# Scan: products with C of four of sixteen states by way of TensorE and ScalarE, six drives on GpSimd

## The chip, the cores and the metric

One Trainium2 chip, one core of it (core 0). The time is the device time of one execution in microseconds; fewer is better. The engines are called PE (TensorE; its weight loads PEld), ACT (ScalarE), DVE (VectorE), POOL (GpSimd) and SP (SyncE, which issues the DMAs).

## The reference, cut to what matters

The program is a chain of layers over 64 sequences: a convolutional tokenizer, a Mamba block with a feed-forward part, a small mixture of experts, an attention layer and a wide mixture of experts. The change touches the recurrence of the Mamba block alone:

```python
def step(h, inp):
    dt_t, B_t, C_t, u_t = inp
    dA = jnp.exp(dt_t[..., None] * A)
    h = dA * h + (dt_t * u_t)[..., None] * B_t[:, None, :]
    y = jnp.einsum('bds,bs->bd', h, C_t)
    return (h, y)
...
y = jnp.swapaxes(ys, 0, 1) + D_param * u
y = y * _silu(z)
return jnp.einsum('ble,de->bld', y, out_proj_w)
```

There are 256 channels (two halves of 128), 16 states and 248 time steps. For every state n the kernel must make a decay exp(dt A_n), a drive dt u B_n, the scan of the two over time, and the product of the state with C_n; the sixteen products are summed with D u. B_n and C_n are rows over time, the same for all channels.

## The kernel before, in words

In the scan everything is f32. `scan` (L774) works through 32 pairs of sequences, one after the other, each with channels on the 128 partitions, two halves k of channels, and 496 columns (two sequences of 248 steps). `all_jobs` (L133) writes out the first and the last pairs and loops over the others, two a turn. Each engine has its own queue in program order; semaphores tie them together. Per pair and state n:

- SP: `refill` (L847) loads row n of the next lap of B and C, broadcast to all partitions, into `bc`, a ring of 8, once POOL's product is done (`parted`). After refill 4 it waits for the gate of the pair before, then loads the pair after next's inputs (`load`, L836) and stores an output.
- ACT: `feed` (L937) writes the decay of each half to a PSUM bank of its own, one bank a half, so it waits until DVE has scanned state n - 1 of that half. After feed(LAST), LAST = 14, `keep_dtu` (L929) copies the next pair's dt u to PSUM (`dtu_ps`, one buffer); after feed(6) `keep_out` (L946).
- DVE: `pair` (L1014) makes drive n + 1 (`make_drive`, L981, from `dtu_ps` and B's row), unless POOL does, and then runs the two scans of state n (`run`, L990); at n = 15 the drive is number 0 of the next pair. After state 2 it gates the pair before (`gate`, L1007), two instructions.
- POOL: `weigh` (L1049) multiplies state n with C's row into `part`; `make_drive` (L1035) makes drives 5, 10 and 15, four states ahead; after n = 8 the dt u of the next pair (`step_times_input`, L1030).
- PE: `add_up` (L886) adds `part` to `y_ps` by matmuls with the identity; at a pair's head the D u matmuls (L913), after the gate of the pair before, and that pair's `project` (L894), eight matmuls.

An f32 matmul is recorded as two passes, each a weight load and a MATMUL; a transpose is one. `state` and `part` are rings of 4 (DEPTH). In the rows below L890 are the add-ups, L901 the projection, L913 the D matmuls, L935 the dtu copies, L943 the decays, L950 the output copy, L987 and L1046 the drives, L1004 the scans, L1011 the gate, L1056 the products with C. Lines beyond belong to later layers: L2162 matmuls and L2173 transposes of the attention, L1375 transposes ahead of the experts, L2404 a copy in the last layer, L662 an exponential before the scan.

## Time and profile before

| what | us |
|---|---|
| median of 3 runs | 4487.67 (4486.27 to 4491.65) |
| profiled execution, its own time | 4490.8 |
| its span, first to last instruction | 4489.0 |
| busy: PE, DVE, ACT, POOL | 3545.3, 3261.1, 1799.9, 2405.6 |
| period of one pair in the scan | 50.03 |

The busy times are over the whole program; the scan is about 1600 us of it, from about 550 to 2150 us, where DVE's share is nine tenths or more in every slice. In the rows, a group gives line, engine, operation, output<-inputs, shapes and count, then busy us and mean ns of one, then idle us of the engine just before, and what ended it. A timeline row gives start, duration, engine, line, and in brackets the idle time before. Merged instructions have one start and one duration together.

### The profile page before, as it was taken

What the parts mean: (1) busy time and instruction counts of PE and PEld (TensorE: products, weight loads), DVE (VectorE), ACT (ScalarE), POOL (GpSimd) and SP (SyncE); (2) the same over time, 40 slices, a digit from 0 to 9 for tenths busy, and PEclk for the clock granted to TensorE, in tenths of its full rate; (3) what the DMA queues carried; (4) which work ended last, traced back from release to release, by engine and by line L of the source; (5) the groups of instructions that cost most, each with busy time, mean ns of one, the idle gap of its engine ahead of it and who ended that gap; (6) DMA issues with size and microseconds to landing.
All of it is one profiled execution on the core that took longest, in us unless ns stands there. A gap on an engine that the chain in (4) does not pass through costs nothing. (4 is left out here: it accounts for less than half of the span.)

```text
span 4489.0 us, 67599 instructions
## 1 busy us (share of the span) xinstructions
PE 3545.3 (79%) x18894; PEld 2399.5 (53%) x18894; DVE 3261.1 (73%) x4548; ACT 1799.9 (40%) x3161; POOL 2405.6 (54%) x1556
## 2 busy tenths in 40 slices
PE   7767775776777677777758559997989949999999
PEld 3433332233322232333327557775768739999998
DVE  5659997999999999999967665555533374444444
ACT  1227764444444444444433335542223333333332
POOL 5436667998899889988967622222210032222222
PEclk8879887998999889988988669998999959999999
DMA  1213335555555555555522210000001120000000
GB/s 54 64 54 137 142 132 193 206 193 191 189 208 196 189 189 209 194 188 189 210 95 78 67 29 22 23 21 19 16 14 33 33 53 11 10 12 9 11 10 10
DMA packets 195521, 438.12 MB, mean 98 GB/s; under 512 B 53736, under 2 KB 115320, under 8 KB 191224
## 3 DMA queue, kind: packets, MB, share of 16 engines
q1 hardware_dynamic: 195448, 437.22, 29.0%
q8 instruction: 37, 0.61, 0.1%
q14 instruction: 36, 0.29, 0.0%
HBM read 357.89 MB, written 79.23 MB: 97 GB/s over the span
## 5 line engine op out<-in xcount | busy, mean ns | idle before, releaser
L1056 POOL TENSOR_TENSOR scan.part<-scan.state,scan.bc 128x992 f32<-128x992 f32 x512 | 1159.3, 2292 | 165.8 <-PE scan.y_ps L890 83.1
L890 PE MATMUL scan.y_ps<-scan.part,keep.ident 128*128 128x496 f32 x2048 | 968.1, 609 | 273.1 <-POOL scan.part L1056 273.1
L943 ACT ACTIVATE scan.decay_ps<-scan.ins,scan.a_neg 128x494 f32<-128x494 f32 x1024 | 689.9, 676 | 870.0 <-DVE scan.state L1004 870.0
L1004 DVE TENSOR_TENSOR_SCAN scan.state<-scan.decay_ps,scan.drive 128x496 f32<-128x496 f32 x832 | 929.7, 1166 | 0.0
L890 PEld LDWEIGHTS scan.y_ps<-scan.part,keep.ident 128*128 128x128 f32 x2048 | 371.5, 195 | 847.8 <-POOL scan.part L1056 532.5
L987 DVE TENSOR_TENSOR scan.drive<-scan.dtu_ps,scan.bc 128x992 f32<-128x992 f32 x416 | 483.6, 1163 | 7.1 <-ACT scan.dtu_ps L935 7.1
L2353 PE MATMUL moe2.y_ps<-moe2.w,moe2.hid 128*128 128x64 f32 x3968 | 473.4, 272 | 0.0
L2353 PEld LDWEIGHTS moe2.y_ps<-moe2.w,moe2.hid 128*128 128x128 f32 x3968 | 462.4, 192 | 12.7 <-issue 10.3
L2465 POOL TENSOR_TENSOR moe2.acc<-moe2.acc,moe2.wy 128x256 f32<-128x256 f32 x217 | 164.1, 756 | 489.6 <-DVE moe2.wy L2424 489.6
L2384 ACT ACTIVATE moe2.hid<-moe2.hid_ps,moe2.b 128x512 f32<-128x512 f32 x248 | 170.4, 687 | 503.3 <-PE moe2.hid_ps L1617 503.3
L1617 PE MATMUL moe2.hid_ps<-moe2.x_top,moe2.w_high 128*128 128x256 bf16 x992 | 271.1, 273 | 19.2 <-DVE moe2.x_low L1581 19.2
L2424 DVE TENSOR_TENSOR moe2.wy<-moe2.y_ps,gate2.weights 128x256 f32<-128x256 f32 x248 | 105.3, 425 | 245.6 <-PE moe2.y_ps L2353 245.6
L2417 DVE TENSOR_SCALAR moe2.hid<-moe2.hid_ps,moe2.b 128x512 f32<-128x512 f32 x248 | 186.0, 750 | 133.9 <-PE moe2.hid_ps L1617 129.3
L913 PE MATMUL scan.y_ps<-scan.ins,scan.d_diag 128*128 128x496 f32 x128 | 114.9, 1052 | 205.9 <-DVE scan.gated L1011 182.8
L1617 PE MATMUL moe2.hid_ps<-moe2.x_top,moe2.w_middle 128*128 128x256 bf16 x992 | 271.1, 273 | 0.0
L1617 PE MATMUL moe2.hid_ps<-moe2.x_low,moe2.w_low 128*128 128x256 bf16 x992 | 271.1, 273 | 0.0
L1046 POOL TENSOR_TENSOR scan.pdrive<-scan.dtu,scan.bc 128x992 f32<-128x992 f32 x96 | 220.1, 2292 | 0.0
L1004 DVE TENSOR_TENSOR_SCAN scan.state<-scan.decay_ps,scan.pdrive 128x496 f32<-128x496 f32 x192 | 216.6, 1168 | 0.0
L325 PE MATMUL tok.taps_ps<-tok.xt,tok.w 128*128 128x506 f32 (+1 forms) x320 | 174.9, 702 | 10.8 <-DMA tok.knobs<-tok_alpha 10.4
L913 PEld LDWEIGHTS scan.y_ps<-scan.ins,scan.d_diag 128*128 128x128 f32 x128 | 36.4, 313 | 262.8 <-issue 255.7
L749 POOL TENSOR_TENSOR min.lost<-min.expo,min.back 128x496 f32<-128x496 f32 x64 | 92.0, 1457 | 151.5 <-DVE min.back L737 151.5
L2259 POOL TENSOR_TENSOR attend.oldb<-attend.old,attend.bo 128x256 f32<-128x256 f32 x31 | 22.6, 729 | 260.2 <-DMA attend.old<-h 260.2
(309 smaller groups left out, 6636.5 us busy)
## 6 DMA issues: line engine op xcount, KB each, us to landing
scan.bc<-rates SPq DMA_DIRECT2D x512, 496.0 KB, 4.2
scan.ins<-spill SPq DMA_DIRECT2D x32, 1488.0 KB, 7.9
spill<-min.kept SPq DMA_DIRECT2D x32, 992.0 KB, 3.8
spill<-min.steps SPq DMA_DIRECT2D x32, 496.0 KB
tok.xt<-xT SPq DMA_DIRECT2D x16, 512.0 KB, 8.5
tokens<-tok.h SPq DMA_DIRECT2D x16, 248.0 KB
tokens<-tok.xn SPq DMA_DIRECT2D x16, 248.0 KB
mixed<-scan.out_sb SPq DMA_DIRECT2D x32, 124.0 KB
```

The source lines that it names most:

```text
L325: last = pe.matmul(taps_ps[a][:, :].rearrange("p (b t) -> p b t", b=2)[:, :, 0:steps], w[:, j, :], xt[s][:, 2 * a:2 * a + 2, j:j + steps], ...
L890: last = pe.matmul(y_ps[k][:, 0:PAIR], ident[:, :], part[n % DEPTH][:, k, :], start=False, stop=(n == STATES - 1))
L943: act.activation(decay[k][:, :, 1:L], dt[:, :, 1:L], ACT.Exp, scale=a_neg[:, k, n:n + 1]).then_inc(decay_ready, 1)
L987: dve.tensor_tensor(drive[n % DEPTH][:, :, :], dtu_ps[:, :, 0:PAIR], over_tiles(bc[n % RING][:, 0, :], KH), ALU.mult).then_inc(driven, 1)
L1004: dve.tensor_tensor_scan(state[n % DEPTH][:, k, :], decay_ps[k][:, 0:PAIR], source[:, k, :], 0.0, ALU.mult, ALU.add).then_inc(scanned, 1)
L1046: pool.tensor_tensor(pdrive[at % 2][:, :, :], dtu[s][:, :, :], over_tiles(bc[n % RING][:, 0, :], KH), ALU.mult).then_inc(pool_driven, 1)
L1056: pool.tensor_tensor(part[n % DEPTH][:, :, :], state[n % DEPTH][:, :, :], over_tiles(bc[n % RING][:, 1, :], KH), ALU.mult).then_inc(parted, 1)
L1617: last = pe.matmul(out, w[:, cols], part[s][a][:, :], start=(n == 0), stop=(n == 2))
L2353: last = pe.matmul(y_ps[e % 2][:, r * D:(r + 1) * D], hid[e % 2][k][:, r % 2, at:at + P], w2[:, e, k, :], start=(k == 0), stop=(k == KE - 1))
L2384: act.activation(hid[e % 2][0][:, :, :].rearrange("p a c -> p (a c)"), hid_ps[e % 2][0][:, :], ACT.Relu, bias=b1[:, e, 0:1]).then_inc(hid_ ...
L2417: dve.tensor_scalar(hid[e % 2][1][:, :, :].rearrange("p a c -> p (a c)"), hid_ps[e % 2][1][:, :], b1[:, e, 1:2], 0.0, ALU.add, ALU.max).th ...
L2465: pool.tensor_tensor(acc[s][:, :, :], old[s][:, :, :] if e == 0 else acc[s][:, :, :], wy[e % 2][:, :, :], ALU.add).then_inc(added, 1)
```

## The change

Products with C. States 0, 4, 8 and 12 (`TURNED`) no longer go to POOL. PE transposes them in four blocks of 124 columns (`columns`), two blocks of both halves at a time, into one PSUM bank `turn_ps` (`turn_state`, first and second half); time then lies on the partitions and ACT's copy to `rows` scales by C's column (`weigh_rows`); PE brings the four blocks back by matmuls with the identity, adding them into `y_ps` (`turn_back`). C's columns come from a load of all 16 rows (`c_rows`), turned by PE (`turn_c`) and copied by ACT (`keep_c`) once a pair; they share `turn_ps`. The engines run these at places fixed in their `pair` functions. `part` is indexed by the twelve other states (`WEIGHED`).

Drives. POOL makes six, 1, 3, 6, 9, 11 and 14, still four ahead, those of 1 and 3 in the pair before. DVE makes ten, and LAST, the last of them, becomes 15. `state` is a ring of 8, with `wait_free` for its reuse. The gate is one instruction over both halves and comes after state 3 (EARLY = 4). The ring rows of turned states are refilled after the scan.

```diff
--- before.py
+++ after.py
@@ -781,11 +781,14 @@
...
     RING = 8
-    POOL_DRIVES = (5, 10, 15)
+    TURNED = (0, 4, 8, 12)
+    POOL_DRIVES = (1, 3, 6, 9, 11, 14)
     LEAD = 4
-    EARLY = 3
+    EARLY = 4
+    BLOCKS = ROWS
+    WEIGHED = [n for n in range(STATES) if n not in TURNED]
     DVE_DRIVES = [n for n in range(STATES) if n not in POOL_DRIVES]
-    NDVE, NPOOL = len(DVE_DRIVES), len(POOL_DRIVES)
+    NDVE, NPOOL, NTURN, NWEIGH = len(DVE_DRIVES), len(POOL_DRIVES), len(TURNED), len(WEIGHED)
     LAST = DVE_DRIVES[-1]
...
@@ -799,15 +802,19 @@
...
         pdrive = [sc.sb(f"pdrive{r}", [P, KH, PAIR]) for r in range(2)]
-        state = [sc.sb(f"state{r}", [P, KH, PAIR]) for r in range(DEPTH)]
+        state = [sc.sb(f"state{r}", [P, KH, PAIR]) for r in range(RING)]
+        c_rows = [sc.sb(f"c_rows{s}", [STATES, 2, PAIR]) for s in slots]
+        c_cols = [sc.sb(f"c_cols{s}", [P, BLOCKS, STATES]) for s in slots]
+        rows = [sc.sb(f"rows{r}", [P, BLOCKS, DI]) for r in range(2)]
         part = [sc.sb(f"part{r}", [P, KH, PAIR]) for r in range(DEPTH)]
-        gated = [sc.sb(f"gated{k}", [P, PAIR]) for k in halves]
+        gated = sc.sb("gated", [P, KH, PAIR])
         out_sb = [sc.sb(f"out_sb{s}", [P, ROWS * D]) for s in slots]
...
         decay = [bank[:, 0:PAIR].rearrange("p (b t) -> p b t", b=2) for bank in decay_ps]
-        y_ps = [sc.bank(f"y_ps{k}") for k in halves]
+        y_ps = sc.ctx.enter_context(nc.psum_tensor("scan.y_ps", [P, KH, 512], F32))
         out_ps = sc.bank("out_ps")
+        turn_ps = sc.bank("turn_ps")
         weights_in, a_ready, zeroed = (sc.sem(n) for n in ("weights_in", "a_ready", "zeroed"))
...
@@ -818,6 +825,23 @@
...
         out_sent = [sc.sem(f"out_sent{s}") for s in slots]
+        c_in = [sc.sem(f"c_in{s}") for s in slots]
+        seen, c_turned, c_ready, turned, rows_ready, returned = (
+            sc.sem(n) for n in ("seen", "c_turned", "c_ready", "turned", "rows_ready", "returned"))
+        def columns(j):
+            return slice(j * HALF, (j + 1) * HALF)
+        def wait_free(eng, t, s, n):
+            if n < RING and is_job(t, s, 0):
+                return
+            where, before = ((t, s), n - RING) if n >= RING else (job_before(t, s), n + RING)
+            if before in TURNED:
+                eng.wait_ge(turned, (number(*where) * NTURN + TURNED.index(before) + 1) * 2)
+            else:
+                eng.wait_ge(parted, number(*where) * NWEIGH + WEIGHED.index(before) + 1)
         LAPS = STATES // RING
@@ -837,6 +861,9 @@
...
                                  ).then_inc(ins_in[s], 16)
+                    sp.dma_start(c_rows[s][:, :, :].rearrange("n x c -> n (x c)"),
+                                 rates[bass.ds(number(t, s), 1)].rearrange("a n x c -> (a n) (x c)")
+                                 ).then_inc(c_in[s], 16)
                 def load_rates(t, s, n):
@@ -846,7 +873,10 @@
                 def refill(t, s, n):
-                    sp.wait_ge(parted, number(t, s) * STATES + n + 1)
+                    if n in TURNED:
+                        sp.wait_ge(scanned, (number(t, s) * STATES + n + 1) * KH + KH)
+                    else:
+                        sp.wait_ge(parted, number(t, s) * NWEIGH + WEIGHED.index(n) + 1)
                     if n + RING < STATES:
...
@@ -862,7 +892,7 @@
...
                     if not is_job(t, s, 0):
-                        sp.wait_ge(gated_ready, number(t, s) * KH)
+                        sp.wait_ge(gated_ready, number(t, s))
                         if not is_job(t, s, PAIRS - 1):
...
@@ -885,11 +915,49 @@
                 def add_up(t, s, n):
-                    pe.wait_ge(parted, number(t, s) * STATES + n + 1)
+                    pe.wait_ge(parted, number(t, s) * NWEIGH + WEIGHED.index(n) + 1)
                     for k in halves:
-                        last = pe.matmul(y_ps[k][:, 0:PAIR], ident[:, :], part[n % DEPTH][:, k, :], start=False,
-                                         stop=(n == STATES - 1))
+                        last = pe.matmul(y_ps[:, k, 0:PAIR], ident[:, :], part[WEIGHED.index(n) % DEPTH][:, k, :],
+                                         start=False, stop=(n == STATES - 1))
                     last.then_inc(summed, 1)
+                def turn_c(t, s):
+                    pe.wait_ge(c_in[s], t * 16 + 16)
+                    if not is_job(t, s, 0):
+                        pe.wait_ge(rows_ready, number(t, s) * NTURN * 2 - 2)
+                    pe.sem_inc(seen, 1)
+                    for j in range(BLOCKS):
+                        last = pe.transpose(turn_ps[0:HALF, j * STATES:(j + 1) * STATES], c_rows[s][:, 1, columns(j)],
+                                            ident[0:STATES, 0:STATES])
+                    last.then_inc(c_turned, 1)
+                def turn_state(t, s, n, half):
+                    at = number(t, s) * NTURN + TURNED.index(n)
+                    pe.wait_ge(scanned, (number(t, s) * STATES + n + 1) * KH + KH)
+                    if half == 1 or n != TURNED[0] or not is_job(t, s, 0):
+                        pe.wait_ge(rows_ready, at * 2 + half)
+                    if n == TURNED[0] and half == 0:
+                        pe.wait_ge(c_ready, number(t, s) + 1)
+                    if n == TURNED[-1] and half == 0 and not is_job(t, s, PAIRS - 1):
+                        pe.wait_ge(c_ready, number(t, s) + 2)
+                    for j in range(2):
+                        for k in halves:
+                            last = pe.transpose(turn_ps[0:HALF, j * DI + k * P:j * DI + (k + 1) * P],
+                                                state[n % RING][:, k, columns(2 * half + j)], ident[:, :])
+                    last.then_inc(turned, 1)
+                def turn_back(t, s, n):
+                    at = number(t, s) * NTURN + TURNED.index(n)
+                    pe.wait_ge(rows_ready, at * 2 + 2)
+                    for k in halves:
+                        for j in range(BLOCKS):
+                            last = pe.matmul(y_ps[:, k, columns(j)], rows[TURNED.index(n) % 2][0:HALF, j, k * P:(k + 1) * P],
+                                             ident[0:HALF, 0:HALF], start=False, stop=False, skip_group_check=True)
+                    last.then_inc(returned, 1)
                 def project(t, s):
@@ -899,24 +967,36 @@
...
                                 last = pe.matmul(out_ps[0:HALF, (2 * half + b) * D:(2 * half + b + 1) * D],
-                                                 gated[k][:, at:at + HALF], half_out[:, k, :], start=(k == 0),
+                                                 gated[:, k, at:at + HALF], half_out[:, k, :], start=(k == 0),
                                                  stop=(k == KH - 1))
...
                 def pair(t, s):
+                    turn_state(t, s, TURNED[0], 0)
                     if not is_job(t, s, 0):
-                        pe.wait_ge(gated_ready, number(t, s) * KH)
+                        pe.wait_ge(gated_ready, number(t, s))
                     pe.wait_ge(ins_in[s], t * 16 + 16)
                     for k in halves:
-                        pe.matmul(y_ps[k][:, 0:PAIR], d_diag[k][:, :], ins[s][:, U, k, :], start=True, stop=False)
+                        pe.matmul(y_ps[:, k, 0:PAIR], d_diag[k][:, :], ins[s][:, U, k, :], start=True, stop=False)
                     if not is_job(t, s, 0):
...
                     for n in range(STATES):
-                        add_up(t, s, n)
+                        if n in TURNED:
+                            if n != TURNED[0]:
+                                turn_state(t, s, n, 0)
+                        else:
+                            add_up(t, s, n)
+                        if n - 1 in TURNED:
+                            turn_state(t, s, n - 1, 1)
+                        if n - 2 in TURNED:
+                            turn_back(t, s, n - 2)
+                        if n == TURNED[-1] - 1 and not is_job(t, s, PAIRS - 1):
+                            turn_c(*job_after(t, s))
+                turn_c(0, 0)
                 all_jobs(pe, PAIRS, pair)
-                pe.wait_ge(gated_ready, PAIRS * KH)
+                pe.wait_ge(gated_ready, PAIRS)
                 project(TURNS - 1, 1)
...
@@ -949,16 +1029,45 @@
...
                     act.activation(out_sb[s][0:HALF, :], out_ps[0:HALF, 0:ROWS * D], ACT.Copy).then_inc(out_kept, 1)
+                def keep_c(t, s):
+                    act.wait_ge(c_turned, number(t, s) + 1)
+                    act.activation(c_cols[s][0:HALF, :, :].rearrange("t j n -> t (j n)"),
+                                   turn_ps[0:HALF, 0:BLOCKS * STATES], ACT.Copy).then_inc(c_ready, 1)
+                def weigh_rows(t, s, n, half):
+                    at = number(t, s) * NTURN + TURNED.index(n)
+                    act.wait_ge(turned, at * 2 + half + 1)
+                    if TURNED.index(n) >= 2:
+                        act.wait_ge(returned, at - 1)
+                    elif not is_job(t, s, 0):
+                        act.wait_ge(returned, at - 1)
+                    for j in range(2):
+                        last = act.activation(rows[TURNED.index(n) % 2][0:HALF, 2 * half + j, :],
+                                              turn_ps[0:HALF, j * DI:(j + 1) * DI], ACT.Copy,
+                                              scale=c_cols[s][0:HALF, 2 * half + j, n:n + 1])
+                    last.then_inc(rows_ready, 1)
                 def pair(t, s):
...
                         feed(t, s, n)
+                        if n == 1 and not is_job(t, s, 0):
+                            weigh_rows(*job_before(t, s), TURNED[-1], 1)
+                        if n - 3 in TURNED:
+                            weigh_rows(t, s, n - 3, 0)
+                        if n - 5 in TURNED:
+                            weigh_rows(t, s, n - 5, 1)
+                        if n == TURNED[-1] + 2 and not is_job(t, s, PAIRS - 1):
+                            keep_c(*job_after(t, s))
                         if n == LAST and not is_job(t, s, PAIRS - 1):
...
                 keep_dtu(0, 0)
+                keep_c(0, 0)
                 all_jobs(act, PAIRS, pair)
+                weigh_rows(TURNS - 1, 1, TURNED[-1], 1)
                 keep_out(TURNS - 1, 1)
...
@@ -996,20 +1105,18 @@
...
                         source = drive[n % DEPTH]
-                    if n >= DEPTH or not is_job(t, s, 0):
-                        dve.wait_ge(parted, count - DEPTH + 1)
+                    wait_free(dve, t, s, n)
                     for k in halves:
                         dve.wait_ge(decay_ready, count * KH + k + 1)
-                        dve.tensor_tensor_scan(state[n % DEPTH][:, k, :], decay_ps[k][:, 0:PAIR], source[:, k, :], 0.0,
+                        dve.tensor_tensor_scan(state[n % RING][:, k, :], decay_ps[k][:, 0:PAIR], source[:, k, :], 0.0,
                                                ALU.mult, ALU.add).then_inc(scanned, 1)
                 def gate(t, s):
-                    dve.wait_ge(summed, (number(t, s) + 1) * STATES)
+                    dve.wait_ge(summed, (number(t, s) + 1) * NWEIGH)
+                    dve.wait_ge(returned, (number(t, s) + 1) * NTURN)
                     dve.wait_ge(out_done, number(t, s))
-                    for k in halves:
-                        dve.tensor_tensor(gated[k][:, :], ins[s][:, SZ, k, :], y_ps[k][:, 0:PAIR],
-                                          ALU.mult).then_inc(gated_ready, 1)
+                    dve.tensor_tensor(gated[:, :, :], ins[s][:, SZ, :, :], y_ps[:, :, 0:PAIR],
+                                      ALU.mult).then_inc(gated_ready, 1)
                 def pair(t, s):
...
@@ -1047,23 +1154,29 @@
...
                 def weigh(t, s, n):
-                    count = number(t, s) * STATES + n
+                    at = WEIGHED.index(n)
                     pool.wait_ge(bc_in[n % RING], laps(t, s, n))
-                    pool.wait_ge(scanned, (count + 1) * KH + KH)
-                    if n >= DEPTH or not is_job(t, s, 0):
-                        pool.wait_ge(summed, count - DEPTH + 1)
-                    pool.tensor_tensor(part[n % DEPTH][:, :, :], state[n % DEPTH][:, :, :],
+                    pool.wait_ge(scanned, (number(t, s) * STATES + n + 1) * KH + KH)
+                    if at >= DEPTH or not is_job(t, s, 0):
+                        pool.wait_ge(summed, number(t, s) * NWEIGH + at - DEPTH + 1)
+                    pool.tensor_tensor(part[at % DEPTH][:, :, :], state[n % RING][:, :, :],
                                        over_tiles(bc[n % RING][:, 1, :], KH), ALU.mult).then_inc(parted, 1)
...
                             make_drive(t, s, n + LEAD)
-                        weigh(t, s, n)
+                        elif n + LEAD - STATES in POOL_DRIVES and not is_job(t, s, PAIRS - 1):
+                            make_drive(*job_after(t, s), n + LEAD - STATES)
+                        if n in WEIGHED:
+                            weigh(t, s, n)
                         if n == STATES // 2 and not is_job(t, s, PAIRS - 1):
...
                 step_times_input(0, 0)
+                for n in range(LEAD):
+                    if n in POOL_DRIVES:
+                        make_drive(0, 0, n)
                 all_jobs(pool, PAIRS, pair)
```

## Rows read from the trace of the kernel before

**Rows 1.** First line of the page; a window's busy us of PE, PEld, DVE, ACT, POOL; PEclk.

```profile
span 4489.0 us, 67599 instructions
...
1200.00:1400.00 200.00, 144.58 (x336) 62.01 (x336) 200.00 (x189) 91.15 (x140) 177.60 (x80) 0.91 0.56 195
```

**Rows 2.** Groups of instructions by line, 1000 to 1800 us, sixteen pairs of the scan.

```profile
L1056 POOL TENSOR_TENSOR scan.part<-scan.state,scan.bc 128x992 f32<-128x992 f32 x256 | 579.5, 2291 | 81.1 <-PE scan.y_ps L890 44.0 <-DVE scan.state L1004 37.1
...
L943 ACT ACTIVATE scan.decay_ps<-scan.ins,scan.a_neg 128x494 f32<-128x494 f32 x512 | 345.0, 676 | 435.6 <-DVE scan.state L1004 435.6
...
L987 DVE TENSOR_TENSOR scan.drive<-scan.dtu_ps,scan.bc 128x992 f32<-128x992 f32 x208 | 241.8, 1163 | 0.0
...
L1011 DVE TENSOR_TENSOR scan.gated<-scan.ins,scan.y_ps 128x496 f32<-128x496 f32 x32 | 19.6, 651 | 0.0
...
L950 ACT ACTIVATE scan.out_sb<-scan.out_ps 124x256 f32<-124x256 f32 x16 | 5.8, 364 | 0.0
```

**Rows 3.** Timeline of DVE, one pair from gate to gate.

```profile
1216.09 1.22 DVE L1011 TENSOR_TENSOR scan.gated<-scan.ins,scan.y_ps 128x496 f32<-128x496 f32 x2
...
1218.33 4.42 DVE L1004 TENSOR_TENSOR_SCAN scan.state<-scan.decay_ps,scan.drive 128x496 f32<-128x496 f32 x4
...
1266.12 1.22 DVE L1011 TENSOR_TENSOR scan.gated<-scan.ins,scan.y_ps 128x496 f32<-128x496 f32 x2
```

**Rows 4.** Timeline of ACT, hand-over to DVE and the copies of dtu.

```profile
1201.61 1.07 ACT L935 ACTIVATE scan.dtu_ps<-scan.dtu 128x496 f32<-128x496 f32 x2
...
1202.62 1.25 ACT L943 ACTIVATE scan.decay_ps<-scan.ins,scan.a_neg 128x494 f32<-128x494 f32 x2
...
1219.54 0.68 ACT L943 ACTIVATE scan.decay_ps<-scan.ins,scan.a_neg 128x494 f32<-128x494 f32 x1 [2.67 <-DVE scan.state L1004]
```

**Rows 5.** Timeline of POOL, three products back to back.

```profile
1234.11 6.76 POOL L1056 TENSOR_TENSOR scan.part<-scan.state,scan.bc 128x992 f32<-128x992 f32 x3
```

**Rows 6.** Timeline of PE and its weight loads after a gate.

```profile
1217.44 3.67 PE L913 MATMUL scan.y_ps<-scan.ins,scan.d_diag 128*128 128x496 f32 x4 [6.65 <-DVE scan.gated L1011]
...
1220.90 3.42 PE L901 MATMUL scan.out_ps<-scan.half_out,scan.gated 128*124 128x64 f32 x16
...
1228.31 0.19 PEld L890 LDWEIGHTS scan.y_ps<-scan.part,keep.ident 128*128 128x128 f32 x1 [0.23 <-issue]
...
1228.72 0.19 PEld L890 LDWEIGHTS scan.y_ps<-scan.part,keep.ident 128*128 128x128 f32 x1 [0.23 <-issue]
...
1267.48 2.81 PE L913 MATMUL scan.y_ps<-scan.ins,scan.d_diag 128*128 128x496 f32 x3 [4.41 <-DVE scan.gated L1011]
```

**Rows 7.** Windows around two gates; PEclk is the granted clock.

```profile
1223.00:1225.00 2.00, 2.00 (x8) 1.55 (x8) 2.00 (x3) 0.50 (x2) 0.00 (x0) 0.50 0.43 117
...
1227.00:1230.00 3.00, 3.00 (x9) 1.36 (x8) 3.00 (x4) 1.38 (x3) 2.63 (x2) 1.00 0.00 0
...
1267.00:1270.00 3.00, 2.52 (x3) 1.15 (x4) 3.00 (x4) 0.42 (x1) 3.00 (x2) 0.59 0.34 122
...
1273.00:1276.00 3.00, 3.00 (x9) 1.33 (x7) 3.00 (x4) 1.18 (x2) 1.35 (x1) 1.00 0.50 175
```

**Rows 8.** Timelines of short PE passes elsewhere, high clock twice, then low.

```profile
3380.43 1.95 PE L2162 MATMUL attend.o_ps<-attend.v,att.maps 128*128 128x128 f32 x16
...
3383.08 1.04 PE L2173 MATMUL attend.oT_ps<-keep.ident,attend.o 128*128 128x128 f32 x8
...
2566.25 0.69 PE L1375 MATMUL pre1.turn_ps<-keep.ident,pre1.xn 128*128 128x128 f32 x2 [0.40 <-DVE pre1.xn L100]
```

**Rows 9.** Groups of ACT over the whole run, nearest forms.

```profile
L662 ACT ACTIVATE min.expo<-min.mag 128x496 f32<-128x496 f32 x64 | 35.7, 610 | 0.0
...
L2404 ACT ACTIVATE moe2.wT<-moe2.wT_all 32x128 f32 x26 | 7.6, 293 | 0.0
```

**Rows 10.** DMA issues: count, KB each, us from issue to landing.

```profile
scan.bc<-rates SPq DMA_DIRECT2D x512, 496.0 KB, 4.2
...
scan.ins<-spill SPq DMA_DIRECT2D x32, 1488.0 KB, 7.9
```


## The prediction

> **What bounds the kernel now.** I read the page's first line and the windows first: in the scan DVE is busy 200.00 of 200 us, POOL 177.60, PE 144.58, ACT 91.15, at a granted clock of 0.91 of the full 2.4 GHz [rows 1]. So the scan runs at DVE's pace. The groups of sixteen pairs show of what a pair is made: thirteen drives (208 over 16) at 1163 ns, 32 scans, two gates of 496 columns [rows 2]. The timeline of DVE gives the period: from gate to gate 1216.09 to 1266.12, 50.03 us [rows 3]. Four scans end to end take 4.42 us [rows 3]; with 1.166 us of the last one that is a step of 1.085 us from start to start, and the drive has about the same. 45 such steps and two gates of 0.57 make 50.0: DVE never waits. All 32 pairs have this period, so one microsecond in it is worth 32.
>
> The second thing to see is how tightly ACT follows. Its decay for state n+1 may start only when DVE has scanned the same half of state n: the scan that starts at 1218.33 is followed by a decay at 1219.54, 1.21 us later, done after 0.68 at 1220.22; DVE's next scan of that half starts at 1220.50 [rows 3, 4]. The slack is 0.28 us, and 1.085 more where DVE makes a drive in between. ACT is half idle, yet what stands before a decay in its queue reaches DVE at once.
>
> **What is taken from DVE.** Six drives on GpSimd in place of three save 3 x 1.085 = 3.26 us a pair; one gate of 992 columns instead of two saves 2 x 0.57 - 1.085 = 0.05. Together 3.31: 46.72 us a pair if nothing waits, or 32 x 3.31 = 106 us in all. POOL's pace is 2.24 us an instruction (three in 6.76 us, 2.29 the last) [rows 5]. It has 12 products, 6 drives and one dtu, 19 x 2.24 = 42.6 us, less than the 44.8 of its 20 now; it stays below DVE. The ring of 8 states lets it lag, and each of its drives is ready well over 4 us before its scan by the schedule below. DMA: the c_rows load adds 62 KB (16 x 992 numbers of 4 bytes) to a pair's 1488 KB of inputs and sixteen ring rows of 496 KB [rows 10]; the inputs land 7.9 us after issue, a ring row 4.2. The inputs are issued about 20 us into the pair and POOL wants them at 28: level, and POOL has 4 us in hand. I cost DMA at nothing; without that cover it would be 1 us a pair.
>
> **What ACT and PE get.** Per turned state: two turns of four transposes, four ACT copies of 124x256, sixteen PE passes back (eight matmuls, each two passes); four add-up passes are gone. Prices: a 124x256 copy from PSUM takes 364 ns [rows 2]. A scale read per partition costs up to 66 ns more, the decay's 676 [rows 2] against 610 of an exponential without it [rows 9]: 0.43 us. Back to back, an ACT instruction of this kind occupies about 0.10 less than it lasts (two decays in 1.25 with 0.68 each, so 0.57; two copies of dtu in 1.07, so 0.50) [rows 4]: two scaled copies hold ACT 0.66 us and are ready after 0.76. A pass of at most 128 columns steps by 0.112 us at the high clock (16 in 1.95) and a transpose by 0.11 (8 in 1.04) [rows 8]; at the low one 0.21 (16 projections in 3.42 [rows 6], 64 columns, and a transpose pair in 0.69 [rows 8], so 0.21 to 0.42). So a turn is 0.45 us (0.6 until ACT sees it), a return 1.8 us, at the low clock 0.9 and 3.4. An add-up is four passes of 0.415 (weight loads at 1228.31 and 1228.72), 1.66 us, at the low clock 3.3 [rows 6].
>
> The new operations cost work off DVE's path. Their price is their place in two in-order queues, and I walk one pair from the scan of state 0 at time 0. Without waits the first scans start at: state 3 at 8.7, 4 at 13.0 (the gate lies before it), 5 at 15.2, 6 at 18.5, 8 at 23.9, 12 at 35.8, 13 at 38.0, 14 at 41.2, 15 at 44.5.
>
> *The end of the pair (the largest wait).* DVE's step 15 begins with the next pair's drive 0, which needs dtu copied to PSUM. LAST is now 15, so ACT copies it only after feed(15) and after weighing the first half of state 12. With s the start of state 14: feed(15)'s second half starts at s + 2.30, the two scaled copies at s + 2.87, the dtu copies at s + 3.53, ready at s + 4.6; DVE wanted it at s + 2.17. That alone is 2.48 us. Before, LAST was 14 and the same copies ended at 1202.68 [rows 4] in time. On top comes keep_c, ahead of feed(15) on ACT. It needs turn_c, which on PE stands behind turn_back(8) and add_up(11), and turn_back(8) waits for ACT's weighing at n = 13. From the start of state 12: weighed at 3.63, returned 5.5, added 7.1, C turned 7.75, kept 7.97 (0.2 for 124x64, from 293 ns for 32x128 [rows 9]), feed(15) until 9.1, copies 9.8, dtu ready 10.85; state 15 starts at 12.0 where 8.7 was due. **3.3 us** a pair, in 31 pairs: +102.
>
> *State 6.* turn_state(0, second half) stands on PE behind the gate's end (12.0), the D matmuls (1.7), eight projections (1.75) and add_up(1) (1.66): ACT sees it at 17.75 and wanted it at 15.9. Its weighing lies before feed(6): ready at 19.1, due 18.45. **0.75 us** x 31 = +23.
>
> *State 8.* Then add_up(2), turn_back(0), add_up(3), turn_state(4): 17.6 + 1.66 + 1.8 + 1.66 + 0.6 = 23.35; ACT wanted it at 22.1; weigh, keep_out (0.26), feed(8) ready at 25.0 where 24.6 was due. **0.42 us** x 32 = +13. The later turns (4, 8) find ACT and PE in step.
>
> *The clock.* Now PE waits 6.65 us for the gate and starts at the low clock, still low at 1223 to 1225, high from 1227; after the next gate (4.41 us idle) it is high again within 6 us [rows 6, 7]. In the new order PE sits idle before turn_back(12), which waits for ACT at n = 1 (3.67), some 5.5 us. So return and add_up(15) run low: 3.67 + 3.4 + 3.3 = 10.4 at most, just before the gate at 10.85. What of the low stretch reaches the D matmuls, or returns after the 3 us wait for the gate, delays state 6: bounds 0 and 5.5 us (all of D, projection, add-up and turn at double). I take 0.7, near the lower end, since low stretches last 3.5 to 9 us and start at 3.67: +22.
>
> The first pair waits for C too: +1. Sum: -106 + 102 + 23 + 13 + 22 + 1 = +55 us. The profiled execution took 4490.8 (span 4489.0), so 4545.8; it lies 3.1 above the median of the runs, 4487.67: **4543 us**.
>
> By the Trainium skill (ScalarE: Activation LUTs, "Rules for kernel authors") an ACTIVATE is budgeted at about 0.3 us plus 0.83 ns an element, an estimate of 0.51 us for 256 columns where the row has 0.364 and I take 0.43; the four weighings on the waits above would then make the sum some 20 us larger.
>
> **Rivals.** *A, mostly hidden (faster).* The C chain and PE's turns arrive in time, since the prices of short passes are from other stages; only the dtu copy at the end of ACT's pair is left. Speaks for it: ACT is 46% busy, PE 72% [rows 1]. Against: add_up(11) and the return are plain work, 3.5 us, which ACT's slack does not cover. Place: drive 0 of the next pair, 2.48 us x 31 = 77; 4490.8 - 106 + 77 - 3.1 = 4459. It decides if the three other waits sum to under 0.8 us a pair. Full gain (no wait at all) is 4382; the order of ACT's queue excludes it unless copies are nearly free.
>
> *B, the low clock reaches the gate's chain.* D, projection, add_up(1) and turn take 11 in place of 5.5 us, before ACT may feed state 6. For it: every gate shown starts low. Against: PE is no longer idle right up to the gate. Another 4.8 us x 31 = +150 above the sum: about 4695.
>
> *C, PE stays low and becomes the bound.* A pair of PE work at the low clock is 12 x 3.3 + 3.3 + 3.4 + 8 x 0.9 + 4 x 3.4 + 0.9 = 68 us; (68 - 50) x 32 = +576, so 5060. Against it, transposes among matmuls run at the high step elsewhere [rows 8]. The Trainium skill (TensorE: Matmul & The Clock Gate, "Part 4: PE-mode transpose") says that transposes don't count as busy for the clock gate; by that rule this case would be likelier. The trace doesn't bear it out where they stand among matmuls.
>
> **How the numbers follow.** Forecast 0.55 (own range 4500 to 4610, the unknown PE and clock terms at 0 to 2 us a pair more), A 0.13 with full gain 0.02 beyond, B 0.22, C 0.04, the rest anywhere between. About 0.2% (9 us) is what a measurement of this kernel can tell from no change; the low end of the forecast's spread and the high of A touch it. Faster 0.15, same 0.07, slower 0.78. The range takes in A and reaches B: 4455 to 4695.
>
> **What would show it.** Right: in the scan a period near 51.8 us; DVE idle some 3 us before the drive at L987, released by ACT's dtu copy, and under 1 us each before the scans of states 6 and 8, released by the decay; ACT waiting on PE's transposes and on the turned C; POOL below DVE. Wrong: DVE still 100% busy with a period under 49.5 (A); PEclk below 0.8 and state 6 late by 4 us or more (B); PE busy all through (C); DVE waiting for POOL's drives or for ring rows, which I cost at nothing.

## The result, and the profile after

The changed kernel takes 4560.56 us, the median of four runs (4556.25 to 4563.9), against 4488.62 of four of the kernel before; the ratio is 1.0159, with a 95% interval of 1.0142 to 1.0177. It is slower by 72 us where 55 was forecast. The profiled executions have spans of 4562.1 and 4489.0 us, 73.1 apart. Ratios, here and below, use fast runs alone; one of the six runs of e2 was slow (7707.02 us) and stands in its median only.

First the page's first line, and one stretch of the scan (busy us of PE, PEld, DVE, ACT and POOL, then the granted clock):

```profile
span 4562.1 us, 74238 instructions
...
1200.00:1400.00 200.00, 148.18 (x628) 91.64 (x628) 180.20 (x166) 110.43 (x202) 164.82 (x74) 0.91 0.55 189
```

DVE, never idle before [rows 1], now waits a tenth of the time, POOL is busy less than before, and ACT a fifth more. No engine is full. So the bound is a chain of waits, and the next view is who waits for whom. The groups of 1000 to 1800 us, in the form of [rows 2]:

```profile
L1163 POOL TENSOR_TENSOR scan.part<-scan.state,scan.bc 128x992 f32<-128x992 f32 x184 | 419.2, 2286 | 141.5 <-DVE scan.state L1111 138.7 <-DMA scan.bc<-rates 1.8
...
L1111 DVE TENSOR_TENSOR_SCAN scan.state<-scan.decay_ps,scan.drive 128x496 f32<-128x496 f32 x306 | 340.9, 1167 | 4.5 <-ACT scan.decay_ps L1023 4.5
...
L1111 DVE TENSOR_TENSOR_SCAN scan.state<-scan.decay_ps,scan.pdrive 128x496 f32<-128x496 f32 x186 | 210.2, 1171 | 12.1 <-ACT scan.decay_ps L1023 12.1
L1096 DVE TENSOR_TENSOR scan.drive<-scan.dtu_ps,scan.bc 128x992 f32<-128x992 f32 x153 | 178.7, 1168 | 63.7 <-ACT scan.dtu_ps L1015 63.7
...
L1046 ACT ACTIVATE scan.rows<-scan.turn_ps,scan.c_cols 124x256 f32<-124x256 f32 x244 | 100.8, 463 | 75.7 <-PE scan.turn_ps L948 75.7
...
L1118 DVE TENSOR_TENSOR scan.gated<-scan.ins,scan.y_ps 128x992 f32<-128x992 f32 x15 | 17.4, 1159 | 0.0
...
L1034 ACT ACTIVATE scan.c_cols<-scan.turn_ps 124x64 f32<-124x64 f32 x15 | 3.3, 223 | 53.0 <-PE scan.turn_ps L932 53.0
```

Four fifths of DVE's idle time, 63.7 of 80.3 us, stand ahead of its drives (L1096) in 15 pairs and end with ACT's copy of dtu; ACT in turn waited 53.0 us for the turned C. POOL waits for DVE and not the other way round. The timeline of DVE shows the same by pair (start, duration, and in brackets the idle time before):

```profile
1227.26 1.19 DVE L1096 TENSOR_TENSOR scan.drive<-scan.dtu_ps,scan.bc 128x992 f32<-128x992 f32 x1 [3.46 <-ACT scan.dtu_ps L1015]
...
1249.85 2.27 DVE L1111 TENSOR_TENSOR_SCAN scan.state<-scan.decay_ps,scan.pdrive 128x496 f32<-128x496 f32 x2 [0.77 <-ACT scan.decay_ps L1023]
...
1255.68 2.27 DVE L1111 TENSOR_TENSOR_SCAN scan.state<-scan.decay_ps,scan.drive 128x496 f32<-128x496 f32 x2 [0.30 <-ACT scan.decay_ps L1023]
...
1281.16 1.19 DVE L1096 TENSOR_TENSOR scan.drive<-scan.dtu_ps,scan.bc 128x992 f32<-128x992 f32 x1 [5.85 <-ACT scan.dtu_ps L1015]
```

These are the three places of the forecast: drive 0 of the next pair, state 6 and state 8. From drive to drive the pair takes 53.90 us; less the three waits, 46.98 are left, against 50.03 before [rows 3]. The wait at the drive has two values: about 3.45 us in 21 pairs, about 5.85 in ten, every third. What lies behind the first is seen on ACT and PE in the same pair, here ACT:

```profile
1224.00 0.22 ACT L1034 ACTIVATE scan.c_cols<-scan.turn_ps 124x64 f32<-124x64 f32 x1 [2.74 <-PE scan.turn_ps L932]
1224.12 1.26 ACT L1023 ACTIVATE scan.decay_ps<-scan.ins,scan.a_neg 128x494 f32<-128x494 f32 x2
1225.31 0.82 ACT L1046 ACTIVATE scan.rows<-scan.turn_ps,scan.c_cols 124x256 f32<-124x256 f32 x2
1226.03 1.10 ACT L1015 ACTIVATE scan.dtu_ps<-scan.dtu 128x496 f32<-128x496 f32 x2
```

Read upwards from DVE's 1227.26: the dtu copies end at 1227.13, behind two scaled copies, behind state 15's decays, behind C, for which ACT had stood idle 2.74 us. And PE, in that pair and then in the next, one of the ten:

```profile
1219.90 2.05 PE L958 MATMUL scan.y_ps<-keep.ident,scan.rows 124*128 124x124 f32 x16 [1.27 <-ACT scan.rows L1046]
1221.79 1.83 PE L920 MATMUL scan.y_ps<-scan.part,keep.ident 128*128 128x496 f32 x4
1223.55 0.41 PE L932 MATMUL scan.turn_ps<-keep.ident,scan.c_rows 16*124 16x16 f32 x4
...
1268.21 2.35 PE L920 MATMUL scan.y_ps<-scan.part,keep.ident 128*128 128x496 f32 x4 [2.13 <-POOL scan.part L1163]
1271.41 3.77 PE L958 MATMUL scan.y_ps<-keep.ident,scan.rows 124*128 124x124 f32 x16 [0.85 <-ACT scan.rows L1046]
1274.98 2.55 PE L920 MATMUL scan.y_ps<-scan.part,keep.ident 128*128 128x496 f32 x4
1277.45 0.41 PE L932 MATMUL scan.turn_ps<-keep.ident,scan.c_rows 16*124 16x16 f32 x4
```

The return starts 3.65 us before C in the first case and 6.04 in the second, with the add-up between them. The difference, 2.4 us, is that between 5.85 and 3.45. Windows of 3 us (the number behind the busy times is the granted clock) show the low of the two levels, 1.2 GHz, in the second case alone. First the return of the first case (PE alone), then the second case:

```profile
1218.00:1221.00 3.00, 1.73 (x11) 1.00 0.73 224
...
1268.00:1271.00 3.00, 2.35 (x4) 0.68 (x4) 3.00 (x4) 1.75 (x4) 3.00 (x3) 0.76 0.44 167
1271.00:1274.00 3.00, 2.59 (x12) 2.59 (x13) 3.00 (x3) 1.60 (x3) 3.00 (x2) 0.50 0.77 234
1274.00:1277.00 3.00, 3.00 (x10) 1.85 (x9) 1.31 (x2) 0.00 (x0) 2.40 (x2) 0.60 0.57 188
```

The scan runs from about 706 to 2312 us in the kernel before (not 550 to 2150, as said above) and from 709 to 2386 after. From the first drive to the end of the last gate that is 1676.3 us after and 1605.9 before, 70.4 more. The first drive starts 3.3 us later, and what follows the scan is 0.5 us shorter. The sum over DVE's waits: 131 at the drives (72 + 58), 25 at state 6, 9.5 at state 8, 3.1 more at the last gate (7.71 us idle against 4.59), less 32 x 3.05 = 98 saved: about 71.

### The profile page after: what moved, and what is told of

Its sections match the earlier page's. It is cut to its first block and busy times, and to the rows that moved or that the text cites. A ratio compares the mean times of both kernels' runs of the same rounds, so it can differ in the third digit from the quotient of the medians.

```text
span 4562.1 us, 74238 instructions
## 1 busy us (share of the span) xinstructions
PE 3663.3 (80%) x21582; PEld 2699.1 (59%) x21582; DVE 3166.0 (69%) x4420; ACT 1984.7 (44%) x3705; POOL 2337.3 (51%) x1524
## 5 line engine op out<-in xcount | busy, mean ns | idle before, releaser
L1163 POOL TENSOR_TENSOR scan.part<-scan.state,scan.bc 128x992 f32<-128x992 f32 x384 | 875.0, 2286 | 299.5 <-DVE scan.state L1111 291.8
L920 PE MATMUL scan.y_ps<-scan.part,keep.ident 128*128 128x496 f32 x1536 | 745.5, 609 | 73.4 <-POOL scan.part L1163 70.8
L1111 DVE TENSOR_TENSOR_SCAN scan.state<-scan.decay_ps,scan.drive 128x496 f32<-128x496 f32 x640 | 712.9, 1167 | 9.3 <-ACT scan.decay_ps L1023 9.2
L958 PE MATMUL scan.y_ps<-keep.ident,scan.rows 124*128 124x124 f32 x2048 | 333.4, 330 | 267.0 <-ACT scan.rows L1046 267.0
L958 PEld LDWEIGHTS scan.y_ps<-keep.ident,scan.rows 124*128 124x128 f32 x2048 | 311.1, 238 | 364.0 <-ACT scan.rows L1046 356.8
L1096 DVE TENSOR_TENSOR scan.drive<-scan.dtu_ps,scan.bc 128x992 f32<-128x992 f32 x320 | 373.9, 1168 | 138.5 <-ACT scan.dtu_ps L1015 138.5
L1111 DVE TENSOR_TENSOR_SCAN scan.state<-scan.decay_ps,scan.pdrive 128x496 f32<-128x496 f32 x384 | 434.1, 1171 | 25.2 <-ACT scan.decay_ps L1023 25.2
L1153 POOL TENSOR_TENSOR scan.pdrive<-scan.dtu,scan.bc 128x992 f32<-128x992 f32 x192 | 440.0, 2291 | 1.1 <-DMA scan.bc<-rates 1.1
L1046 ACT ACTIVATE scan.rows<-scan.turn_ps,scan.c_cols 124x256 f32<-124x256 f32 x512 | 211.6, 463 | 160.4 <-PE scan.turn_ps L948 160.4
L948 PEld LDWEIGHTS scan.turn_ps<-keep.ident,scan.state 128*124 128x124 f32 x1024 | 124.6, 139 | 131.6 <-issue 84.1
```

The costliest lines, as they stand in the source:

```text
L920: last = pe.matmul(y_ps[:, k, 0:PAIR], ident[:, :], part[WEIGHED.index(n) % DEPTH][:, k, :], start=False, stop=(n == STATES - 1))
L958: last = pe.matmul(y_ps[:, k, columns(j)], rows[TURNED.index(n) % 2][0:HALF, j, k * P:(k + 1) * P], ident[0:HALF, 0:HALF], start=False, st ...
L1046: last = act.activation(rows[TURNED.index(n) % 2][0:HALF, 2 * half + j, :], turn_ps[0:HALF, j * DI:(j + 1) * DI], ACT.Copy, scale=c_cols[s ...
L1096: dve.tensor_tensor(drive[n % DEPTH][:, :, :], dtu_ps[:, :, 0:PAIR], over_tiles(bc[n % RING][:, 0, :], KH), ALU.mult).then_inc(driven, 1)
L1111: dve.tensor_tensor_scan(state[n % RING][:, k, :], decay_ps[k][:, 0:PAIR], source[:, k, :], 0.0, ALU.mult, ALU.add).then_inc(scanned, 1)
L1153: pool.tensor_tensor(pdrive[at % 2][:, :, :], dtu[s][:, :, :], over_tiles(bc[n % RING][:, 0, :], KH), ALU.mult).then_inc(pool_driven, 1)
```

## The experiments

Each is compared with the kernel before on the same chip. Medians differ by a few us from chip to chip (the kernel before had 4484.9, 4485.0 and 4489.67 on three), so the ratio counts. Theory and rival are those of each expectation.

**C turned earlier on PE (e1).** Theory 1: DVE's largest wait is ACT's queue, held by keep_c. Rival: it is only the late dtu copy.

```diff
+if n == TURNED[-2] + 2 and not is_job(t, s, PAIRS - 1):
+    turn_c(*job_after(t, s))
 if n - 2 in TURNED:
     turn_back(t, s, n - 2)
-if n == TURNED[-1] - 1 and not is_job(t, s, PAIRS - 1):
-    turn_c(*job_after(t, s))
```

> Only the order on PE changes: the next pair's C is turned ahead of turn_back(8) instead of behind turn_back(8) and add_up(11). Theory 1 (ACT's queue is held by keep_c, which waits for PE's C): DVE's wait ahead of the next pair's drive 0 falls from 3.45 us (21 pairs) and 5.85 us (10 pairs) to some 2.5 us in all 31; 4561 - 21 x 0.95 - 10 x 3.35 = about 4507 us. Rival (the wait is only the late copy of dtu, the C chain is hidden): unchanged, 4561 us.

Measured: 4525.65 us, ratio 1.0094 (1.0079 to 1.0108). The wait falls to between 2.5 and 2.9 us, with 4.5 to 4.6 in five pairs, 94.8 us over the scan in place of 130.8. So theory 1 holds in its mechanism, and what is left, 2.5 us as worked out, is the dtu copy behind feed(15) and the two scaled copies. The time is 19 us above the expected 4507: most waits lie 0.15 to 0.4 us above 2.5, and in one pair of six turn_back(8) runs low (3.78 us), which now delays the turn of state 12 and so the weighing ahead of dtu.

**State 15 scanned ahead of drive 0 (e2).**

```diff
-elif not is_job(t, s, PAIRS - 1):
-    make_drive(*job_after(t, s), 0)
 run(t, s, n)
+if n == STATES - 1 and not is_job(t, s, PAIRS - 1):
+    make_drive(*job_after(t, s), 0)
```

> Only DVE's order changes: state 15 is scanned before the next pair's drive 0 is made. Theory 1: state 15's decay is itself late by keep_c, about 1.1 us (3.5 where the clock is low), and the dtu copy is then just in time; the 3.45 and 5.85 us become about 1.2 and 3.6; 4561 - 31 x 2.25 = about 4491 us. Rival (only the dtu copy): the wait goes entirely, 4561 - 31 x 4.2 = about 4430 us.

Measured: 4521.97 us, ratio 1.0079 (1.0066 to 1.0092), faster than the changed kernel but above theory 1's 4491. The waits of DVE over 1000 to 1800 us (engine, line, waited for: us, times, longest):

```profile
DVE scan.state L1111 <- ACT scan.decay_ps L1023: 57.1, 47, 2.3
DVE scan.state L1111 <- DVE scan.drive L1096: 4.1, 16, 0.3
DVE scan.drive L1096 <- ACT scan.dtu_ps L1015: 2.7, 16, 0.2
```

The wait at the drive is down to 0.17 us, and 1.0 us at state 15 took its place, as theory 1 had it. But state 6 went from 0.8 to 2.3 us in nearly every pair. This was in neither expectation. The trace shows the low clock again, now behind the gate: the four D matmuls last about 3.4 us in nearly every pair, 1.93 in the changed kernel (one pair each, e2 first):

```profile
1225.57 3.40 PE L982 MATMUL scan.y_ps<-scan.ins,scan.d_diag 128*128 128x496 f32 x4 [2.48 <-DVE scan.gated L1118]
...
1296.59 1.93 PE L982 MATMUL scan.y_ps<-scan.ins,scan.d_diag 128*128 128x496 f32 x4 [1.69 <-DVE scan.gated L1118]
```

**Both (e3).**

> Both orders at once. Theory 1: what is left is about 0.25 us ahead of drive 0 and the waits of states 6 and 8 (0.81 and 0.30 us); a period of about 48.4 us and 4435 to 4445 us, below both kernels. Rival (ACT and PE are too loaded, the waits move on to the next state): 4490 us or more.

Measured: 4487.93 us, ratio 1.0004 (0.9995 to 1.0012): level with before, some 45 us above what theory 1 gave and at the rival's 4490: the waits moved on. The end of the pair nearly behaves (0.5 to 0.7 us, 19 in all where theory 1 has 8, and 0.25 more a pair for state 0 behind its own drive). The largest loss is at state 6, 58.7 us in all where theory 1 has 25, with 2.3 to 2.5 in two pairs of three. PE in such a pair, the D matmuls behind the gate (timeline):

```profile
1210.80 3.44 PE L982 MATMUL scan.y_ps<-scan.ins,scan.d_diag 128*128 128x496 f32 x4 [2.48 <-DVE scan.gated L1118]
1214.08 1.84 PE L969 MATMUL scan.out_ps<-scan.half_out,scan.gated 128*124 128x64 f32 x16
```

and a window of it (busy us of PE, granted clock):

```profile
1211.00:1214.00 3.00, 3.00 (x4) 0.52 0.47 153
```

The D matmuls take 3.44 us where the changed kernel has 1.93. This is rival B of the prediction, in small: the low stretch has moved from ahead of C to the gate's chain, 1.5 us instead of up to 5.5.

**The turned states alone, three drives on POOL (e4).**

```diff
-    POOL_DRIVES = (1, 3, 6, 9, 11, 14)
+    POOL_DRIVES = (5, 10, 15)
```

> The turned states alone: POOL's drives are 5, 10 and 15 again, thirteen stay on DVE, and LAST is 14. Theory 1: nothing is taken from DVE but the second gate instruction, and keep_c still comes before the dtu copy: 1.5 us a pair (3.9 where the clock is low), so 4535 to 4570 us, slower than before. Rival (the turned states are free and the loss comes from the six drives): at or below 4489 us.

Measured: 4638.08 us, ratio 1.033 (1.0312 to 1.0348). The side is theory 1's, the size is not, 68 us above its range: drive 0 waits 1.6 or 3.0 to 3.2 us, 75.6 in all, and DVE waits 69.9 more for decays, mostly 2.2 to 2.5 at state 6 and 5.5 in two pairs. One of the two:

```profile
1440.09 2.27 DVE L1111 TENSOR_TENSOR_SCAN scan.state<-scan.decay_ps,scan.drive 128x496 f32<-128x496 f32 x2 [5.47 <-ACT scan.decay_ps L1023]
```

Ahead of it, PE's D matmuls, projection and add-up last 3.67, 3.42 and 3.28 us, all at the low clock; this is rival B of the prediction at its full price. In most other pairs the D matmuls alone are low. The expectation had left the decays out.

**Extra matmuls ahead of C (e5).** The changed kernel with six matmuls of the identity at n = 9 and two at n = 10.

```diff
+if n == 9:
+    for r in range(6):
+        pe.matmul(out_ps[:, 256:384], ident[:, :], ident[:, :], start=True, stop=True)
+if n == 10:
+    for r in range(2):
+        pe.matmul(out_ps[:, 256:384], ident[:, :], ident[:, :], start=True, stop=True)
```

> The changed kernel with eight extra matmuls of the identity by itself, 128 columns into an unused part of a PSUM bank, on PE at n = 9 and n = 10, where it waits 2.13 and 0.85 to 1.27 us; they change nothing that is computed. Theory (in every third pair PE falls to the low clock ahead of turn_back(8), which costs ACT's wait for C 2.4 us): the ten waits of 5.85 us fall to 3.45, 4561 - 24 = about 4537 us. Rival (the clock has nothing to do with it, or the extra work is in the way): 4561 us or more.

Measured: 4540.04 us, ratio 1.0116 (1.0101 to 1.0131). DVE's waits, same stretch and form:

```profile
DVE scan.drive L1102 <- ACT scan.dtu_ps L1021: 55.3, 16, 3.5
DVE scan.state L1117 <- ACT scan.decay_ps L1029: 16.6, 30, 0.8
```

The longest is 3.5: every wait of 5.85 has gone, over the whole scan. turn_back(8) is at the high clock in every pair, as in this one:

```profile
1264.40 2.05 PE L958 MATMUL scan.y_ps<-keep.ident,scan.rows 124*128 124x124 f32 x16 [0.82 <-ACT scan.rows L1052]
```

More work on PE made the kernel about 20 us faster. So the ten long waits were the clock.

**The turns of states 0 and 4 earlier on PE (e6),** on top of e3; the two turns leave their old places.

```diff
 turn_state(t, s, TURNED[0], 0)
+turn_state(t, s, TURNED[0], 1)
 if not is_job(t, s, 0):
...
+if n == 1:
+    turn_state(t, s, TURNED[1], 0)
```

> e3 with two turns moved up on PE: the second half of state 0 ahead of the gate's wait, the first half of state 4 right behind add_up(1). Theory (ACT's decay of state 6 is late only because PE turns state 0 behind the gate, D, the projection and add_up(1), at the low clock in two pairs of three): the waits of state 6 (58.7 us in all) and state 8 (10 us) go, about 4488 - 65 = 4423 us. Rival (PE has too much work in that stretch and the wait moves to a later state): 4470 us or more.

Measured: 4423.52 us, ratio 0.9858 (0.9841 to 0.9875), as expected. DVE's waits:

```profile
DVE scan.drive L1098 <- ACT scan.dtu_ps L1017: 8.7, 16, 0.8
DVE scan.state L1113 <- DVE scan.drive L1098: 4.1, 16, 0.3
DVE scan.state L1113 <- ACT scan.decay_ps L1025: 1.4, 3, 0.5
```

and the stretch of 200 us:

```profile
1200.00:1400.00 200.00, 161.90 (x719) 100.60 (x718) 196.40 (x181) 121.29 (x220) 178.55 (x81) 0.95 0.62 206
```

The same instructions as the changed kernel, in another order, are 137 us a run cheaper by the two medians. DVE is busy 196.40 of 200 us. The D matmuls still last 2.5 to 3.6 us in most pairs, the low clock, yet no decay waits for them any more.

**And dtu ahead of the weighing (e7).** On top of e6, keep_dtu before weigh_rows(12, first half).

> e6 with the dtu copy ahead of weighing state 12's first half on ACT. Theory: the last wait of DVE at drive 0 (0.5 to 0.7 us, and 0.26 behind it) goes too, some 25 us less than e6, about 4400 us. Rival: the weighing, now later, delays the decay of the next pair's state 0; no better than e6.

Measured: 4418.46 us, ratio 0.9845 (0.9829 to 0.9862). The lowest median, but 5 us and not 25 below e6, within what the runs spread (4406.26 to 4424.69). The wait at the drive went, and 17.4 us at decays came back in 25 places, up to 2.0: the rival in part.

**Extra matmuls at the pair's end (e8),** on top of e3: twelve ahead of turn_back(12), eight ahead of the gate's wait.

> e3 with extra matmuls as in e5, twelve ahead of turn_back(12), where PE waits 3.4 us, and eight ahead of the gate's wait, where it waits 2.5 us. Theory (the 2.3 to 2.5 us that DVE waits at state 6 in two pairs of three are the low clock in the D matmuls and before): these fall to 0.8 us, 21 x 1.55 = 32 us less, about 4455 us. Rival (they come from the order alone): 4488 us.

Measured: 4525.26 us, ratio 1.0085 (1.0071 to 1.01), 37 us worse than e3. State 6 improved, to 0.8 us in 17 of 31 pairs (47.8 us in all from 58.7), but the drive waits 2.5 to 2.75 us in two pairs of three. PE in such a pair (timeline):

```profile
1201.13 2.92 PE L920 MATMUL scan.y_ps<-scan.part,keep.ident 128*128 128x496 f32 x4 [2.12 <-POOL scan.part L1168]
...
1204.94 3.78 PE L958 MATMUL scan.y_ps<-keep.ident,scan.rows 124*128 124x124 f32 x16
```

and its clock in the window over the return:

```profile
1205.00:1208.00 3.00, 3.00 (x15) 0.50 0.87 259
```

The low stretch now lies over turn_back(8), ahead of state 12's turn, which ACT must weigh before dtu. With two of PE's gaps filled, the low stretch came behind another; e6 won because it took PE's work off ACT's path, and not by holding the clock.

**Turned states alone in the good order (e9):** e7 with POOL's drives (5, 10, 15).

> e7 with POOL's drives 5, 10 and 15 as before the change, so thirteen drives on DVE: the turned states alone, in the order that doesn't hold DVE. Theory (with the queues in order the turned states cost DVE nothing, and the whole gain comes from the three drives moved): about 3.2 us a pair more than e7, 4490 us, level with before. Rival (POOL's lighter load or the longer ring of states helps by itself): 4470 us or less.

Measured: 4526.21 us, ratio 1.0083 (1.0066 to 1.0099), not level with before. The timeline shows DVE waiting 0.70 us at state 10 and 0.30 at state 15, both fed by POOL's drives, 30 us over the scan and most of the 37. At state 15 ACT has just copied dtu and C, and DVE makes no drive in between. At state 10 ACT's feed stands behind a weighing of state 4 that waited 1.80 us for PE's turn. PE in that pair:

```profile
1226.85 3.68 PE L983 MATMUL scan.y_ps<-scan.ins,scan.d_diag 128*128 128x496 f32 x4 [2.22 <-DVE scan.gated L1120]
1230.32 3.42 PE L969 MATMUL scan.out_ps<-scan.half_out,scan.gated 128*124 128x64 f32 x16
1233.53 3.31 PE L920 MATMUL scan.y_ps<-scan.part,keep.ident 128*128 128x496 f32 x4
```

D, projection and add-up are all low, as in nearly every pair of e9. So rival B's chain stands here in full, and with both turns of state 0 ahead of it, it costs DVE 0.70 us a pair. That the 0.70 would go at the high clock is not shown.

**Six drives alone (e10),** the kernel before with POOL_DRIVES = (5, 7, 9, 11, 13, 15).

> The kernel before with six drives on POOL (5, 7, 9, 11, 13, 15) and nothing else. Theory (POOL has no room for them unless products leave it): 16 products, 6 drives and one dtu, 23 x 2.245 = 51.6 us a pair where DVE would need 46.8; POOL is the bound, at least 4489 + 1.6 x 32 = 4540 us. Rival (the turned states weren't needed): about 4390 us.

Measured: 4539.91 us, ratio 1.0116 (1.0099 to 1.0132), as expected. The stretch of 200 us:

```profile
1200.00:1400.00 200.00, 146.80 (x331) 59.71 (x330) 182.05 (x171) 88.36 (x136) 200.00 (x90) 0.90 0.55 185
```

and DVE's wait, 1000 to 1800 us:

```profile
DVE scan.state L1004 <- POOL scan.part L1056: 71.8, 32, 3.4
```

POOL is full. So neither half of the change pays alone in the orders tried: the drives need the room that the turned states make on POOL.

## Why the prediction was near, and which steps missed

- **Saved on DVE**, 3.31 us a pair forecast, 3.05 measured (50.03 to 46.98): 98 in place of 106. Without a wait DVE's instructions overlap by 0.08 us in the timeline (a drive of 1.16 us, the next scan 1.08 after its start). Each of the three waits of a pair loses that, about 0.25 us together, nearly all of the difference; the sum didn't have it.
- **The end of the pair**, 3.3 us forecast. With the clock high it is 3.45. The place and the chain were as told: C behind the return and add_up(11), then feed(15), the weighing, dtu. e1 and e2 each took the part away that was given to them.
- **State 6**, 0.75 forecast, 0.77 to 0.85 measured; **state 8**, 0.42 and 0.30.
- **The clock: the step that failed.** I took 0.7 us a pair for it, at the gate's chain. The sum was about right, 24 us measured for 22, but by luck: the place was wrong. State 6 has no long wait in the changed kernel, where the D matmuls take 1.93 us in all pairs but the first. As forecast, turn_back(12) runs low (3.77 us in place of 2.05), but its stretch ends before the gate. The low clock cost 2.4 us in ten pairs ahead of C, where the prediction priced turn_back(8) and add_up(11) at the high clock alone. e5 shows it. The forecast missed that the shorter gaps, too, can come before a low stretch; the rows that it read showed this only after the wait for the gate [rows 6, 7].
- **The tail and the head**: 3.1 us at the last gate and 3.3 ahead of the scan weren't in the sum, but for 1. The first is the return of state 12 and the add-up behind it. Of the second, 0.7 is the first drive's wait (7.77 for 7.12, forecast 1). The rest can't be given to the change: in the profiles of e1 to e10 the first drive starts anywhere from 697 to 711 us.
- **The size.** The profiles lie 73 us apart where 55 was forecast. The terms that differ: 8 less saved, 5 more at the end of the pair, 2 more at state 6, 2 more for the clock, 3 less at state 8, and 5 of tail and head that the sum didn't have.
- **Prices**: the scaled copy lasts 463 ns where 430 was taken. By the Trainium skill (ScalarE: Activation LUTs, "Rules for kernel authors") the estimate was 0.51; the row lies nearer to mine, and neither moves the verdict. Pass and turn prices held: sixteen returns in 2.05 us, four transposes in 0.60. In the low stretch sixteen returns take 3.77.
- **DMA and POOL** at nothing: POOL waits 1.8 us in all from 1000 to 1800 us for a ring row, and DVE for neither.
- **The rivals.** A didn't come (DVE idle a tenth). B didn't in the changed kernel, but did at a fraction of its price in e2 and e3, once the pair's end was mended, and in full in two pairs of e4. C: 36 transposes a pair, and the mean granted clock of the whole run is 0.899 against 0.901. The rule cited with C, from the Trainium skill (TensorE: Matmul & The Clock Gate, "Part 4: PE-mode transpose"), would have the clock lower with them; no such effect shows in this mean, and e6, with the same transposes, has 0.914. No run isolates them.

## What to carry to other kernels

Before handing idle engines more work, write down what stands behind each new instruction in its queue, and who waits for that: here ACT was 55% busy (46% before) and still cost DVE 4 us a pair at the drive alone. The same instructions cost 72 us in one order and gained 61 to 67 in two others, so try the order before judging the idea. A helper that feeds the bound engine at every step should do its other work only where that engine has something of its own to do, and nothing it waits for should stand behind work that could come later.

## What the runs showed of the hardware beyond what was expected

PE's granted clock fell in the middle of a pair, in every third pair of the changed kernel: after 2.13 us idle, within the add-up that followed. Windows of half a microsecond (PE alone) in the pair shown above:

```profile
1269.00:1269.50 0.50, 0.50 (x2) 1.00 0.30 103
1269.50:1270.00 0.50, 0.50 (x2) 0.58 0.95 357
```

It stayed low until about 1276.4. The shorter idle time behind this add-up, 0.85 us in place of 1.27, is a result: the add-up took 2.35 us in place of 1.93. In the pair before, PE had the same work and the same 2.13 us idle ahead of the same add-up, and the clock stayed high. Which pairs were hit followed a fixed pattern in each kernel, and another one in each order (ahead of C every third; five of 31 in e1; behind the gate two of three in e3). So eight idle-time matmuls removed ten waits of 2.4 us in e5, and twenty elsewhere came with 37 us more in e8. Why one pair of three is hit and the others aren't stays open.
